# Eight matmuls of ones behind the transpose of the negated maxima in a diffusion-transformer block

**Trace summary.** The page is one execution under the profiler, slowest core; times in us unless marked ns, Lnnn a source line. Parts: engine busy times, 40 slices in busy tenths (PEclk is TensorE's granted clock), DMA queues, the critical chain, the costliest instruction groups (busy, mean ns, idle before and its releaser), DMA issues.

```text
span 441.7 us, 8239 instructions
## 1 busy us (share of the span) xinstructions
PE 339.7 (77%) x2713; PEld 262.7 (59%) x2713; DVE 251.7 (57%) x561; ACT 202.9 (46%) x543; POOL 197.1 (45%) x244
## 2 busy tenths in 40 slices
PE   6638498694996996995986868955451699999993
PEld 2415375573865865864856647542331598989982
DVE  3264346779589698787897884474417432322320
ACT  2402565595693783874964738233120233242320
POOL 3631503695375564745844917246131213232422
PEclk9566789899798897998998989565555599999999
DMA  8781654616417427637367112897720302111121
GB/s 255 286 206 29 141 133 85 153 37 156 115 31 144 100 41 150 180 88 174 83 123 194 28 32 88 301 381 241 245 79 3 95 0 66 28 59 49 31 62 37
DMA packets 36695, 52.24 MB, mean 118 GB/s; under 512 B 10495, under 2 KB 28744, under 8 KB 36390
## 3 DMA queue, kind: packets, MB, share of 16 engines
q1 hardware_dynamic: 27948, 34.69, 31.5%
q10 hardware_dynamic: 7056, 12.41, 9.0%
q0 software_dynamic: 1648, 4.59, 3.5%
HBM read 42.81 MB, written 9.31 MB: 118 GB/s over the span
## 4 chain that ended last, share of the span: by engine, by line
PE 54%; DMA 13%; DVE 11%; POOL 8%; issue 7%; ACT 3%; ACTq 2%; SPq 2%; DVEq 0%; POOLq 0%
PE ps L580 50%; DMA W<-nmT 7%; PE ps L584 4%; DMA d_q<-hold 2%; DVE hold L1611 2%; ACTq L1179 2%; POOL W L1479 2%; POOL W L1470 2%; POOL W L1487 2%; DMA W<-d_delta 1%; DMA prepi<-in__lenS 1%; SPq L507 1%; ACT hold L1000 1%; DVE mx L1714 1%; DMA out_x<-hold 1%
## 5 line engine op out<-in xcount | busy, mean ns | idle before, releaser
L580 PE MATMUL ps<-W 125*32 125x112 f32 (+2 forms) x1280 | 90.9, 267 | 43.0 <-DMA W<-nmT 30.8
L580 PEld LDWEIGHTS ps<-W 125*32 125x32 f32 (+2 forms) x1280 | 68.1, 127 | 65.7 <-DMA W<-nmT 34.1
L1714 DVE TENSOR_REDUCE mx<-ps 112x2 f32<-112x750 f32 x64 | 59.9, 936 | 38.9 <-PE ps L580 38.1
L1188 ACT ACTIVATE W<-ps 125x448 f32<-125x448 f32 x96 | 50.8, 542 | 39.2 <-PE ps L580 38.8
L580 PE MATMUL ps<-hold,proj 128*128 128x128 f32 (+2 forms) x288 | 55.9, 343 | 3.1 <-ACT W L1107 2.0
L1362 ACT ACTIVATE hold<-ps,consts 128x128 f32<-128x128 f32 x88 | 25.0, 370 | 50.2 <-PE ps L580 50.2
L580 PEld LDWEIGHTS ps<-hold,proj 128*128 128x128 f32 x288 | 40.1, 201 | 12.5 <-issue 3.8
L584 PE MATMUL ps<-consts,hold 112*128 112x112 f32 (+3 forms) x136 | 28.8, 303 | 22.8 <-DMA hold<-d_x,hold 5.6
L1591 POOL DMA_INDIRECT out_x<-hold x11 | 16.3, 1479 | 62.5 <-DVE hold L1992 60.0
L580 PE MATMUL ps<-hold 128*128 128x128 f32 (+4 forms) x256 | 37.4, 299 | 8.5 <-DVE hold L1611 5.8
L580 PE MATMUL ps<-proj,hold 128*125 128x256 f32 (+1 forms) x128 | 41.7, 468 | 1.1 <-ACT hold L1082 1.0
(11 more groups left out here) (167 smaller groups left out, 574.0 us busy)
## 6 DMA issues: line engine op xcount, KB each, us to landing
W<-in_L_ffn_W SPq DMA_DIRECT2D x10, 1024.0 KB, 11.4
W<-in_L_ffn_W ACTq DMA_DIRECT2D x6, 1024.0 KB, 6.8
d_k<-W SPq DMA_DIRECT2D x16, 281.2 KB, 3.5
W<-d_k SPq DMA_DIRECT2D x16, 281.2 KB
hold<-in_ctxT SPq DMA_DIRECT2D x8, 375.0 KB, 3.8
W<-d_k SPq DMA_DIRECT2D x16, 187.5 KB
W<-d_q SPq DMA_DIRECT2D x48, 56.0 KB, 3.2
d_x<-hold ACTq DMA_DIRECT2D x8, 224.0 KB, 2.6
```

What stands on the lines that cost most here:

```text
L580: return pe.matmul(o, lhsT=l, rhs=r, start=start, stop=stop, skip_group_check=True)
L1188: act.activation(pexp[g % 2][0:LT, t, :], pE[n % 2][0:LT, 0:HG * T], ACT.Exp).then_inc(exp_done, 1)
L1714: dve.tensor_reduce(mx[:, 2 * i:2 * i + 2], pS[0:T, :, 0:L], X, ALU.max).then_inc(mx_done, 1)
```

**Old kernel.**

- median of three runs: 443.85 us (442.79 to 444.97)
- profiled execution, its own time: 443.59 us
- its span in the trace: 441.7 us
- TensorE matmul busy (PE): 339.7 us, 77% of the span
- VectorE busy (DVE): 251.7 us, 57%
- ScalarE (ACT) / GpSimd (POOL) busy: 202.9 us, 46% / 197.1 us, 45%
- mean granted TensorE clock: 0.84 of full speed
- share of the chain that ended last: PE 54%, DMA 13%, VectorE 11%, GpSimd 8%

**Task.**

```python
scores = jnp.einsum('bhqd,bhkd->bhqk', q, k)          # B 8, 16 heads, 112 queries, 375 keys
scores = scores * tau[:, :, None, None] + delta[:, None, None, :]
scores = scores / jnp.sqrt(jnp.asarray(DK, scores.dtype))
p_attn = jax.nn.softmax(scores, axis=-1)
x = jnp.einsum('bhqk,bhkd->bhqd', p_attn, v)
```

**Modification.** Behind the transpose, TensorE first waits until all exponentials of the batch before have been made (they are the readers of the bank), and then multiplies a 128x128 bf16 tile of ones by the same ones read four times, which is 512 columns, eight times over. Each product overwrites the whole bank `pE[1]`; nothing reads it before `a_scoresT` overwrites it. `a_max` runs eight times, so 64 matmuls are added.

```diff
                 if b >= 1:
                     pe.wait_ge(o_evac, b)
                 tr(pOb[0:3 * NH, 0:T], nm[:, :, :].rearrange("p t h -> p (t h)"), idb).then_inc(nmT_ps, 1)
+                if b >= 1:
+                    pe.wait_ge(exp_done, KT * NG * b)
+                for _ in range(8):
+                    mm(pE[1], onesb[:, :], onesb[:, :].unsqueeze(1).to_broadcast([128, 4, 128]), True, True)
```

**Forecast.** TensorE, waiting for the maxima DMA and then slowed by a low clock, was taken to bound the middle batches. About five batches at some 1.5 us each, less new waits, gave about 4.5 us: 439.3 us, range 434.5 to 444.0.

**Effect.** The kernel now needs 1.1% less time.

The changed kernel took 437.51 us (median of 20 runs, 433.05 to 445.02) against 442.32 us of the kernel before (20 runs): a ratio of 0.9891, 95% interval 0.9858 to 0.9924, or 1.1% less. So the change is faster by 0.5% in one series and by 1.1% in the other. Ratios and intervals in this document compare the fast runs of each kernel alone, the runs within 1.5% of its fastest, so they can differ from the ratio of the medians over all runs. The profiled execution took 440.44 us, somewhat above the median; its span is 438.7 us, its mean granted clock 0.859 (0.84 before).

The account below looks back on a forecast made before the run.

Parts of the forecast that it names:

- The total: Whole kernel: about 4.5 us saved over about five batches, likeliest 439.3 us, range 434.5 to 444.0; faster 0.63.
- new waits: Loss set against the clock gain: later fp32 product behind the transpose delays VectorE's rescaling, then the quantization, by 1.9 us.
- The clock step: Around TensorE's wait for the maxima: clock holds in somewhat over half the batches, low for shorter in the rest; some 1.5 us each.
- The idle time: TensorE before the maxima land: eight matmuls take 1.9 us, work ends near 170.1 instead of 168.2, about 2.1 us idle remain.
- The added time itself costs nothing there: In TensorE's wait for the maxima DMA, the eight matmuls' 1.9 us fill idleness and so cost nothing.
- a VectorE instruction that looked blocked: VectorE's 2.82 us instruction at 170.75, expected to absorb some of the 1.9 us delay.
- The strongest way to slower: Clock falls anyway in the remaining gap, VectorE's 1.9 us delay reaches TensorE in half the batches: about 450 us; slower 0.10.

**Why the prediction was right, and where its steps were not.**

**The main cause.** The gain comes from the time that TensorE's clock is low around the wait for the maxima, the DMA that brings the negated row maxima of a batch. Without the change the mean granted clock was 0.839, with it 0.861 and, in a second series, 0.857. That it is the work of the matmuls, and not their wait or their place in the order, is shown by three runs. With one column instead of 512 in each matmul the clock was 0.840 and the time that of before (ratio 0.9993, interval 0.9952 to 1.0034). With the eight moved to the last place ahead of the wait, behind `t_dg2` and the values, so that they delay neither, the clock was 0.864 and the gain 1.5%. With sixteen there the clock was 0.878 and the gain 1.9%. In the two profiled executions the low stretch halved in batches 2 to 4, from 6.8 to 3.4 us; the blocks of 28 matmuls that begin when the DMA is through went from 5.46, 5.46 and 5.24 us to 4.49, 4.56 and 4.58, together 2.5 us, most of the 3.0 us between the two spans (441.7 and 438.7 us). How much of that is chance a single pair of traces cannot tell: the one-column kernel held the clock in batches 2 and 3 with nothing added.

The page "TensorE: Matmul & The Clock Gate" of the Trainium skill ("HAM oscillation") says that waits on DMA between bursts of matmuls bring the clock down and that the next burst starts slow. In batches 2 to 4 of the kernel before the trace agrees: the clock fell 1.3 to 2.0 us before the burst began. In the changed kernel it does not: the clock fell between 0.1 us before the burst and 2.1 us into it.

**The total.** Forecast were 439.3 us from 443.85, 1.0% less, in a range of 434.5 to 444.0. Measured were 437.51 us and 1.1% less, and 0.5% less in a second series. That the first series meets the forecast so closely is partly luck. The sum was some 7.5 us of clock less some 3 us of new waits; in the profiled execution the blocks gave 2.5 us, and TensorE's waits for the quantized rows grew by 1.1 us.

**The clock step, right in kind.** The forecast said that the clock would hold in somewhat over half of the batches and be low for a shorter time in the rest. In the profiled execution it held in none of batches 1 to 6, and was low for 3.4 us in each. Batch 5, which was already at 3.4 us, therefore gained nothing. The forecast took about 1.5 us from each of five batches, less new waits; it was 0.7 to 1.0 us from each of three. A kernel with the change in every round but the last did hold the clock in batches 3 to 5 of its trace; so the share differs from one execution to the next.

**The idle time, too short.** Left before the DMA is through, it was put at 2.1 us and was 1.8 to 3.1 us, 2.7 in the mean. The matmuls cost 1.90 us as estimated, but in batch 4 TensorE's last work before the wait ended only 1.49 us later after the transpose (4.01 us instead of 2.52): `t_dg2`, the small fp32 product behind the transpose, had stood idle for VectorE before, so part of their time only replaced a wait. In that batch the DMA also came 0.54 us later after the transpose.

**"The added time itself costs nothing there": true of eight in the middle batches, as far as the trace shows, and wrong as a rule.** TensorE was idle there anyway, but consumers of its later work wait. The forecast named one, VectorE's rescaling behind `t_dg2`, and set its delay at 1.9 us; the quantized hidden rows started 3.43 us after the transpose instead of 2.7, so 0.7 us. It hoped that part would vanish in a VectorE instruction that looked blocked, and in batch 4 all but 0.2 us did. TensorE's waits for the quantized rows grew from 0.9 to 2.0 us, both in the last rounds. The other consumer it did not name: ScalarE copies the values, and behind that copy stands its split of the next keys, so that late values make late keys. With eight matmuls the keys' write came 6.36 us after the transpose instead of 6.16, and TensorE waited for no keys. With sixteen in the same place it came 7.85 us after it, and TensorE's waits were 5.7 us for quantized rows and 3.1 us for keys; that kernel was 0.7% slower than before although its mean clock was 0.871. With sixteen between `t_dg2` and the values, which delays the values alone, the waits for keys were 9.0 us and the times 439.2 us and more, against 431.45 us with sixteen behind both. With eight behind both the kernel took 435.58 us at about the same mean clock as the change (0.864 against 0.861), so the change as it stands seems to pay something for its place; its trace shows the 1.1 us of waits, and the rest is not shown.

**The strongest way to slower** was that the clock falls all the same and VectorE's delay passes through to TensorE. The clock did fall in each batch of the profiled execution, for a shorter time; the delay passed through in each batch only with sixteen matmuls, where, with the late keys, it turned the sign.

**What stays open**: why the low stretch behind the landing came in every one of batches 2 to 6 in both traces of the change, and only in batch 6 of these in that of the eight behind the values. TensorE's idleness was shorter there in most batches, by up to 1.2 us, but not in all: after 2.78 us in batch 4 the clock fell in the second trace of the change and held in the other kernel. Both traces of the change are of executions above their kernel's median (440.44 and 443.01 us), the other of one below (432.12 us). No run separated the place from chance. Open, too, is what a delay of `t_dg2` of about 0.8 us costs by itself: moving it behind the values, with no matmul added, gave 443.95 against 442.93 us and no longer waits of TensorE in the trace.

**What to carry to other kernels.**

Work whose result nobody reads paid here, where TensorE waits for a DMA: the windows after the wait, at a clock of 0.5 with TensorE fully busy, price what it can give back. Put it last before the wait, behind everything that another engine is waiting for, and size it by the idle time that the trace shows: sixteen matmuls there gave 1.9%, the same sixteen ahead of two products that other engines read cost 0.7%. Judge it by the mean clock over many runs, since single traces of one kernel differ. Follow each consumer of the work that is put off, through the engine's fixed order, to what stands behind it there.

**What the runs showed of the hardware that was not expected.**

- The clock can fall after the wait is over: in the changed kernel, batch 4, it stood at 1.0 through 3.07 us of idleness and fell 0.8 us into dense work. The kernel before has it too, in batch 1, where it fell 1.0 us after a wait of 4.40 us:

```profile
80.53 0.67 PE L580 MATMUL ps<-W 102*125 102x112 bf16 x8 [4.40 <-DMA W<-nmT]
```

```profile
80.00:81.00 1.00, 0.47 (x8) 0.47 (x8) 0.97 (x2) 0.00 (x0) 1.00 (x1) 1.00 0.68 140
81.50:82.00 0.50, 0.40 (x4) 0.40 (x5) 0.50 (x1) 0.49 (x2) 0.50 (x1) 0.52 0.52 135
```

- Idle time alone does not tell whether it falls: a low stretch followed 1.82 us of idleness in batch 3 of the change, and none followed 3.23 us in batch 3 of the kernel with one column instead of 512.
- The mean granted clock of the kernel before ranged from 0.821 to 0.853 over 29 runs, and the time from 446.67 to 436.60 us, mostly with it (correlation -0.81). So part of the scatter of this kernel goes with the clock; which of the two moves the other the correlation does not show.
